# PSUM evictions moved from VectorE to ScalarE, and one barrier narrowed, in a fused linear-attention and FFN layer

## What was changed

Three edits. (1) In the pass over x, all 128 copies to XT are on ScalarE. (2) In stage one of half 0 both copies to WTB are on ScalarE. (3) The barrier between half 0 and half 1 becomes a light handoff; `emit_b3` gets explicit waits on the counters of VectorE and of the queues of X1R and X1F for its first two tiles.

```diff
@@ the pass over x @@
-            eq = 's' if (t_i % 2 == 0) else 'v'
-            w(eq, 't', xtp[t_i])
+            w('s', 't', xtp[t_i])
             if t_i >= 4:
-                w(eq, 't', kvq[t_i - 4])
-            if eq == 's':
-                em('s', lambda s, r2=r2, r4=r4: s.copy(
-                    XT[:, r4 * E:(r4 + 1) * E], PT[r2][:, 0:1024]).then_inc(SS, 1))
-            else:
-                em('v', lambda v, r2=r2, r4=r4: v.tensor_copy(
-                    XT[:, r4 * E:(r4 + 1) * E], PT[r2][:, 0:1024]).then_inc(SV, 1))
-            xte[t_i] = (eq, inc(eq))
+                w('s', 't', kvq[t_i - 4])
+            em('s', lambda s, r2=r2, r4=r4: s.copy(
+                XT[:, r4 * E:(r4 + 1) * E], PT[r2][:, 0:1024]).then_inc(SS, 1))
+            xte[t_i] = inc('s')
@@ emit_b3 @@
+        ysnap = {0: C['y0'], 1: C['y1']}
+        zsnap = {0: C['z0'], 1: C['z1']}
+        vsnap = C['v']
...
                 if tau >= 2:
                     w('y', 'v', addv[tau - 2])
+                else:
+                    w('y', f'y{r}', ysnap[r])
+                    w('y', 'v', vsnap)
                 em('y', lambda s_, th=th, r=r: s_.dma_start(
                     out=X1R[:, r * E:(r + 1) * E],
                     in_=x[th * 128:(th + 1) * 128, :]).then_inc(SYL[r], 16))
@@ emit_stage1, half 0 @@
                 if oc >= 1:
-                    w('t', 'v', wte[oc - 1])
+                    w('t', 's', wte[oc - 1])
...
-                em('v', lambda v, ro=ro: v.tensor_copy(
+                em('s', lambda s, ro=ro: s.copy(
                     WTB[:, ro * 2048: ro * 2048 + 1024],
-                    PT[0][:, 0:1024]).then_inc(SV, 1))
-                wte1 = inc('v')
-                em('v', lambda v, ro=ro: v.tensor_copy(
+                    PT[0][:, 0:1024]).then_inc(SS, 1))
+                wte1 = inc('s')
+                em('s', lambda s, ro=ro: s.copy(
                     WTB[:, ro * 2048 + 1024: ro * 2048 + 2048],
-                    PT[1][:, 0:1024]).then_inc(SV, 1))
-                wte[oc] = inc('v')
+                    PT[1][:, 0:1024]).then_inc(SS, 1))
+                wte[oc] = inc('s')
...
-                        w('t', 'v', wte_lo[oc])
+                        w('t', 's', wte_lo[oc])
@@ the two halves @@
-        emit_big_stage(w3, SC3, HB, GB, EC, AF.Copy, w3t, h)
-        barrier()
+        g4_ = emit_big_stage(w3, SC3, HB, GB, EC, AF.Copy, w3t, h)
+        if h == 0:
+            light_handoff(g4_)
+        else:
+            barrier()
```

More of the change, by code:

```diff
@@ L254, in build @@
             if t_i >= 2:
-                w('t', xte[t_i - 2][0], xte[t_i - 2][1])
+                w('t', 's', xte[t_i - 2])
             for c in range(EC):
@@ L276, in build @@
             W_ = 192 if tj < OT else 128
-            w('t', xte[tj][0], xte[tj][1])
+            w('t', 's', xte[tj])
             if tj >= 4:
@@ L407, in emit_b3 @@
                     w('v', f'z{r}', x1st[tau - 2])
+                else:
+                    w('v', f'z{r}', zsnap[r])
                 em('v', lambda v, r=r: v.scalar_tensor_tensor(
@@ L416, in emit_b3 @@
                     w('y', f'z{r}', x1st[tau - 2])
+                else:
+                    w('y', f'z{r}', zsnap[r])
                 em('y', lambda s_, th=th, r=r: s_.dma_start(
@@ L477, in emit_stage1 @@
                 wtp[oc] = inc('t')
-                w('v', 't', wtp[oc])
+                w('s', 't', wtp[oc])
                 if oc >= 2:
-                    w('v', 't', mmv[(oc - 2, 1)])
-                    w('v', f'w{ro}', cw[oc - 2])
-                em('v', lambda v, ro=ro: v.tensor_copy(
+                    w('s', 't', mmv[(oc - 2, 1)])
+                    w('s', f'w{ro}', cw[oc - 2])
+                em('s', lambda s, ro=ro: s.copy(
                     WTB[:, ro * 2048: ro * 2048 + 1024],
-                    PT[0][:, 0:1024]).then_inc(SV, 1))
-                wte1 = inc('v')
-                em('v', lambda v, ro=ro: v.tensor_copy(
+                    PT[0][:, 0:1024]).then_inc(SS, 1))
+                wte1 = inc('s')
+                em('s', lambda s, ro=ro: s.copy(
                     WTB[:, ro * 2048 + 1024: ro * 2048 + 2048],
-                    PT[1][:, 0:1024]).then_inc(SV, 1))
-                wte[oc] = inc('v')
+                    PT[1][:, 0:1024]).then_inc(SS, 1))
+                wte[oc] = inc('s')
                 wte_lo[oc] = wte1
-                w('s', 'v', wte[oc])
+                w('s', 's', wte[oc])
                 em('s', lambda s, oc=oc, ro=ro: s.dma_start(
@@ L520, in emit_stage1 @@
                 if g_i == 0 and h == 0:
-                    w('t', 'v', wte[oc])
+                    w('t', 's', wte[oc])
                 for c in range(EC):
```

## What the kernel has to compute

```python
Q = x @ wq.T; K = x @ wk.T; V = x @ wv.T          # x 16384 x 1024, D = 64
energy = K.T @ V                                  # 64 x 64, over all 16384 tokens
x = layernorm(x + (Q @ energy * sqrt(3 / 64)) @ wo.T)
h = silu((x @ w1.T) * s1) * ((x @ w2.T) * s2)     # 4096 wide
h = gelu((h @ h1.T) * sh1)                        # 4096 x 4096
h = gelu((h @ h2.T) * sh2)                        # 4096 x 4096
x = layernorm(x + (h @ w3.T) * s3)
```

## Baseline

| | |
|---|---|
| time, median of 2 runs | 3412.38 us (3360.5 to 3464.27) |
| profiled execution, time | 3321.02 us |
| profiled execution, span of its slowest core | 3319.5 us (all cores 3305.6 to 3319.5) |
| PE busy | 2849.6 us (86%) |
| DVE busy | 507.4 us (15%) |
| ACT busy | 429.8 us (13%) |
| POOL busy | 244.4 us (7%) |
| the chain that ended last | PE 75%, DVE 5%, DMA 5%, issue 3%, ACT 3% |

### Its profile

One profiled execution on the slowest core, in us unless ns is written; L12 is line 12 of the kernel. 1 busy time (PEld: TensorE's weight loads), 2 busy tenths in 40 slices (PEclk: granted clock), 3 DMA queues, 4 the chain that ended last, 5 costly groups with the idle time before them and its releaser, 6 DMA issues.

```text
span 3319.5 us, 40456 instructions; the slowest of 8 cores (3305.6 to 3319.5 us)
## 1 busy us (share of the span) xinstructions
PE 2849.6 (86%) x16601; PEld 1443.2 (43%) x16601; DVE 507.4 (15%) x929; ACT 429.8 (13%) x534; POOL 244.4 (7%) x460
## 2 busy tenths in 40 slices
PE   5763588899999999999999649989999999999990
PEld 4652244444444444444444324434444444444440
DVE  2332222211111111111111132210000000000002
ACT  2222111100000000000000123320000000000012
POOL 2220011100000000000000000000000000000000
PEclk9896799999999999999999869999999999999995
DMA  7994455555555556666655423322222122222112
GB/s 108 137 144 98 102 108 114 104 113 134 131 129 127 127 127 128 127 127 127 127 127 127 121 98 106 101 84 76 76 76 76 64 81 78 76 77 77 69 57 95
DMA packets 89170, 347.16 MB, mean 105 GB/s; under 512 B 10904, under 2 KB 10976, under 8 KB 70560
## 3 DMA queue, kind: packets, MB, share of 16 engines
q0 software_dynamic: 64800, 218.73, 34.7%
q10 hardware_dynamic: 14976, 92.28, 6.8%
q1 hardware_dynamic: 9216, 33.56, 2.9%
HBM read 361.83 MB, written 109.05 MB: 142 GB/s over the span
## 4 chain that ended last, share of the span: by engine, by line
PE 75%; DVE 5%; DMA 5%; issue 3%; ACT 3%; DVEq 0%; SPq 0%; ACTq 0%; POOL 0%; POOLq 0%
PE PA L611 30%; PE PB L611 29%; PE PT L575 3%; PE PA L515 3%; PE PA L523 3%; PE PB L523 3%; PE PB L515 3%; DMA X1R<-x 2%; DVE WTB L586 2%; DMA X1R<-x1s 1%; ACT TS L530 1%; DVE WTB L482 1%; ACT TS L347 1%; DVE X1F L408 1%; DVE X1F L683 1%
## 5 line engine op out<-in xcount | busy, mean ns | idle before, releaser
L611 PE MATMUL PA<-HB,WTB 128*128 128x512 bf16 x2560 | 569.1, 382 | 11.8 <-DMA WTB<-h1t 6.0
L611 PE MATMUL PB<-HB,WTB 128*128 128x512 bf16 x2560 | 562.3, 379 | 0.0
L611 PE MATMUL PA<-GB,WTB 128*128 128x512 bf16 x2048 | 454.2, 382 | 5.9 <-DMA WTB<-h2t 5.9
L611 PE MATMUL PB<-GB,WTB 128*128 128x512 bf16 x2048 | 449.9, 379 | 0.0
L611 PEld LDWEIGHTS PA<-HB,WTB 128*128 128x128 bf16 x2560 | 250.3, 98 | 310.1 <-issue 21.9
L611 PEld LDWEIGHTS PB<-HB,WTB 128*128 128x128 bf16 x2560 | 248.9, 98 | 292.5
L586 DVE COPY WTB<-PT 128x1024 bf16<-128x1024 bf16 x288 | 192.5, 689 | 989.0 <-PE PT L575 989.0
L611 PEld LDWEIGHTS PA<-GB,WTB 128*128 128x128 bf16 x2048 | 200.2, 98 | 243.3 <-issue 12.0
L611 PEld LDWEIGHTS PB<-GB,WTB 128*128 128x128 bf16 x2048 | 198.9, 98 | 234.2
L575 PE MATMUL PT<-IDB,WSB 128*128 128x128 bf16 x2304 | 165.0, 220 | 53.3 <-DVE WTB L586 44.2
L515 PE MATMUL PA<-X1T,WTB 128*128 128x512 bf16 x512 | 124.7, 387 | 72.3 <-DVE WTB L482 54.2
(11 more groups left out here) (117 smaller groups left out, 1389.5 us busy)
## 6 DMA issues: line engine op xcount, KB each, us to landing
WSB<-h POOLq DMA_DIRECT2D x128, 512.0 KB, 7.2
XB<-x POOLq DMA_DIRECT2D x128, 256.0 KB, 5.9
h1t<-WTB ACTq DMA_DIRECT2D x32, 1024.0 KB, 8.4
h2t<-WTB ACTq DMA_DIRECT2D x32, 1024.0 KB, 8.2
WTB<-h1t POOLq DMA_DIRECT2D x32, 1024.0 KB, 5.1
WTB<-h2t POOLq DMA_DIRECT2D x32, 1024.0 KB, 5.1
WSB<-w POOLq DMA_DIRECT2D x64, 256.0 KB, 5.4
wt<-WTB ACTq DMA_DIRECT2D x32, 512.0 KB, 6.0
```

The costliest lines, as they stand in the source:

```text
L611: first=first, last=last, src_buf=src_buf: fi(t.matmul(PP[rp][:, g_i * 512:(g_i + 1) * 512], WTB[:, so * H + b * 1024 + j * 128: so * H + ...
```

## A guess before measuring

The prediction took TensorE to bound the kernel over most of its span. Its terms, 0, -7 and -3, summed to -10 us on 3319.5; the timed result was placed at 3345 us because earlier timed runs lay higher, range 3300 to 3420.

## On the chip

The kernel needs nearly the same time, 0.2% less.

The change makes the kernel 0.2% faster: the ratio of after to before is 0.998, with a 95% interval of 0.9974 to 0.9986. The median of all 38 runs of the kernel before is 3,327.69 us, of all 39 runs after 3,322.36 us; 0.2% of the first is 6.7 us, between 4.7 and 8.7. About a third of the runs of either kernel are disturbed (the cores of one die at a lower clock, up to 3,789 us in all), and every ratio in this document leaves these out: the medians of the others are 3,325.9 and 3,320.4 us. The two timed runs of before that stood ahead of the prediction (3360.5 and 3464.27 us) were not typical: 26 of the 38 lie between 3321.9 and 3334.0 us.

What follows compares the result with a forecast made beforehand.

Steps and rivals of the forecast that it cites:

- so I place the timed result at 3345 us: Whole kernel: timed result forecast at 3345 us, placed above the profiled scale because earlier timed runs were 3360.5 and 3464.27 us.
- the term of -7 us for stage one: Stage one, first half: ScalarE's first WTB copy ends 0.23 us earlier in each of 32 rounds, 7 us less.
- The sum, -10 us: Whole kernel: stage one -7 and handoff -3, with 0 for the pass over x; 0.3% of 3319.5 us.
- The pass over x: Pass over x: it goes at the pace of its DMA, so moving 64 copies to ScalarE counts 0.
- each copy has a tile's time to spare: Pass over x: ScalarE's copies total 130 us in about 285 us, so their slower speed costs 0.
- could start near 457.56, ending at 458.57: Stage one, first half: ScalarE's first copy after transposes ending at 457.46; ends 0.23 us earlier than VectorE's.
- The handoff: Middle of the kernel: the light handoff gets the X1R load in early, so the add follows its matmuls; some 3 us less.
- The 1874.4: Middle of the kernel: time at which the add's matmuls were said to be ready, against an add waiting until 1877.48.
- The rival, +31 us: Pass over x and stage one: slower copy sets the pace, 0.32 us each, about 3351 us; no chance of its own given.

## Afterwards

### Why the prediction was half right: the mechanisms held, the size of one term and the starting level did not

**The main cause of the outcome.** The change is 0.2% faster (ratio 0.998, 0.9974 to 0.9986; 6.7 us) because it shortens two waits of TensorE, which is busy for 86% of the span. One lies in stage one of the first half, where tiles of w1 and w2 are transposed by TensorE and copied from PSUM to WTB before they are used, in 32 rounds. The other lies at the middle of the kernel, between the halves. The stretches around them became 2.3 and 2.5 us shorter.

In stage one, VectorE used to make the copy that TensorE waits for behind a multiply, 0.66 us after the transposes had ended. ScalarE starts it 0.20 us after them but needs 1.01 us in place of 0.68. The difference is 0.13 us a round. That the place behind the multiply was the cost was shown by a kernel that left both copies on VectorE and only put them ahead of the multiply: it took 3310.2 us against 3324.5 for the kernel before in the same series (ratio 0.9952, 0.9938 to 0.9966), and TensorE's waits in the stage fell from 54.2 to 41.4 us. Moving the copies to ScalarE brought those waits only to 50.5 us. So in this stage the gain comes from escaping the queue behind the multiply, and the slower engine gives most of it back.

At the middle, the barrier let the load of x for the first residual add start only after the last activation. With the light handoff it is issued 9.5 us ahead of that activation, and the add starts 2.21 us after the activation's start in place of 5.55.

**The steps that failed.** Two did. One is "so I place the timed result at 3345 us": the level came from two timed runs of 3360.5 and 3464.27 us that were not typical, and the kernel before takes 3327.69 us in the median of 38. The other is the term of -7 us for stage one: 2.3 us came, since ScalarE starts its copy 0.20 us behind the transposes and not 0.10, and since some 2 us were lost at the stage's end.

**The sum, -10 us.** It was right in sign and larger than the 6.7 us measured (4.7 to 8.7). One of its three terms was clearly off.

- The pass over x (128 tiles, each transposed by TensorE and copied from PSUM to XT), forecast at 0: right as far as can be told. With that edit alone the ratio was 1.0001 (0.9991 to 1.0012). That "each copy has a tile's time to spare" was not so for every copy: TensorE waited for the copies 5.0 to 10.5 us in all, where before it waited for none. But its other waits fell by as much, those for the loads of XB above all, and it was idle for 66.9 us of the pass against 67.2 before (means of the eight cores). The pass itself takes some 243 us, and not 285.
- Stage one, forecast at -7 us: right in mechanism, over-sized three times. The step that failed was "could start near 457.56, ending at 458.57", that is, ScalarE starting 0.10 us after the transposes. It starts 0.20 us after them (455.73 against 455.53), and TensorE's wait for the copy went from 1.71 to 1.58 us, 0.13 and not 0.23 a round. Over the stage the waits fell by 3.7 us (54.2 to 50.5), and the stage took 312.9 us against 315.2.
- The end of stage one, for which the sum had no term: 1.7 to 2.1 us were lost there. GpSimd's first load of the next stage waits until the last store of WTB has landed, and that store is issued behind the second copy. TensorE's wait for this load rose from 2.6 us to 4.3 with stage one alone changed and to 4.7 in the full change. With the second copy put back on VectorE it was 2.3 us, and the waits in the stage were still 50.5. Behind the round's transposes the store was issued only 0.2 us later than before, but it took 4.62 us to land and not 3.14, on every core with a 16 KB packet of the instruction queue ahead of its last packet. That packet is not all of it: with stage one alone changed it came behind on three cores, where the store landed after 3.20 us, and TensorE still waited 3.65 us there on average (4.70 on the other five). The rest of this wait stays open.
- The handoff, forecast at -3 us: right. From the last activation's start to the first add it went from 5.55 to 2.21 us, that is -3.3. The 1874.4 at which the prediction had the add's matmuls ready is the end of the second tile's; the first tile's, which the add reads, end at 1873.99, and in the change the add starts 0.25 us behind them, which makes the saving 3.2 us and not 3.1. The second tile gave back 0.4: the two adds were 11.4 us apart before and are 11.7 apart after, as a mean of the cores. SyncE now issues the second tile's load 0.88 us after the first tile's store (1879.58 - 1878.70), where it was 0.37 (1884.50 - 1884.13). The added waits on counters stand in between; that they are what takes this time was not tried. The stretch shortened by 2.5 us. With the handoff alone the ratio was 0.9994 (0.9984 to 1.0005), so its worth is read from the traces and not from the times.

2.3 and 2.5 us make 4.8, at the lower edge of the interval measured. The rest, up to 4 us by that interval, is not placed: the pass over x, with equal code, differs by 2.4 us between single traces.

**The rival, +31 us.** Its price, 0.32 us for each of the 64 moved copies in the pass over x and for each round of stage one, was paid in neither place. In the pass over x, waits for ScalarE took the place of waits for the DMA. In stage one the slower copy did set the wait, but from an earlier start, which the rival left out.

**A table load was no danger.** ScalarE now goes from Silu to Copy and back 32 times. The traces count 22 ACT_TABLE_LOADs before and 22 after, so that switch brings no table load. The Trainium skill, "ScalarE: Activation LUTs", section "Table sets: the hidden batching unit", says that cheap functions such as copy are part of every table set; the trace agrees.

**The time, 3345 us.** The forecast for the change was -10 us, but it was put on a level drawn from two timed runs, 3360.5 and 3464.27 us. More runs gave 3327.69 as the median before, 6.7 us above the profiled execution (3321.02). Read against the 3412.38 us of those two runs, the stated time said 2% faster, which the sum never said; read against 3327.69 it said 0.5% slower. The sum taken from 3327.69 would have given 3317.7, and 3322.36 was measured. That 3322.36 lies within the stated range of 3300 to 3420 owes more to the width of the range than to its centre.

### What to carry to other kernels

When TensorE waits for an eviction (a copy out of PSUM), look first at when the eviction starts after its input is ready, and what stands ahead of it on its engine. Reordering one queue was worth 16 us here, moving the copies to the engine that was free but 0.33 us slower each was worth about 2.3. And follow the last round of a loop to the first load of the next: what stands between an eviction, the store behind it and the load that waits for this store is paid there. Here the store's issue moved by 0.2 us and its landing by 1.7.

### What the runs showed of the hardware that was not expected

- A copy starts 0.20 us (ScalarE) or 0.24 us (VectorE) after the modelled end of the transposes that it waits for, and the Silu only 0.10 us after its matmuls. From a WTB copy's end to the matmul it releases pass 0.37 us, with VectorE (458.80 to 459.17) as with ScalarE (456.74 to 457.11). Of the waits of 1.30 and 1.58 us, some 0.6 is this passing on, which a faster copy would not shorten.
- ScalarE's second copy starts 0.10 us before the first one's end (456.64 against 455.73 + 1.01). The Trainium skill, "ScalarE: Activation LUTs", section "What ACT_TABLE_LOAD costs", states an overlap of about 93 ns between ACTIVATEs that follow one another; for these copies the trace agrees, within 0.01 us.
- A store lands late where a 16 KB packet of the instruction queue comes ahead of its last packets. In the last round of stage one that was so on 13 of 56 traced cores: the packet took 0.9 to 1.0 us, and the 512 KB store landed 4.53 to 5.08 us after its issue. On the 43 others the packet started with the store's last one or behind it, and the store landed after 2.64 to 3.32 us. This is read from the packets; no run moved the packet alone. On core 0 GpSimd's load followed the store's issue after 5.07 us in the change (667.97 to 673.04) and after 3.84 us before (672.42 to 676.26).
